# Softmax attention heads of a four-layer decoder: unrolled groups, 64-row score products in the two row halves of the array

### Which function is being tuned?

```python
q, k, v = (split_heads(x @ W) for W in (Wq, Wk, Wv))   # layers 0, 2 and 3; 16 heads of 8
score = jnp.einsum('bhqd,bhkd->bhqk', q, k) * scale    # float32; layers 0 and 3: causal mask
score = score - jnp.max(score, axis=-1, keepdims=True)
weights = jax.nn.softmax(score, axis=-1)
attn = jnp.einsum('bhqk,bhkd->bhqd', weights, v)
x = x + merge_heads(attn) @ Wo
```

### What does the change do?

`self_attention_heads` is kept for layer 1 under the name `square_heads`. The three softmax layers get `softmax_heads`, which has the following differences. All eight groups are written out, with no loop and no register. `kT` holds the keys once, without zeros, written by one ACT copy of 128 partitions in place of two of 64; the six memsets of `kT` are gone. A score product contracts over 64 rows at `tile_position` 0 or 64. In the transposed scores the products of the two halves follow each other, and the two mask products come behind them; the scores of narrow query tiles take heads of the same half together. The key stacks are made on POOL instead of DVE, ahead of the query stacks, and POOL splits group g+3 during group g. The exponentials, the row maxima, the shift, the products with the values and the order on PE stay as they were.

```diff
-        kT = sbuf("kT", [P, 3, 2, 2, SEQ], BF16)
+        kT = sbuf("kT", [P, 3, 2, SEQ], BF16)
...
+        def keys_on_pool(pool, g):
+            pool.wait_ge(pool_chain.handle, pool_chain.at(g * SPLIT))
+            if g >= 2:
+                pool.wait_ge(k_ps.handle, k_ps.at(g - 1))
+            stack_keys(pool, g % 2, parts, stack_k)
...
+        def pool_group(pool, g):
+            if g + 2 <= LAST:
+                keys_on_pool(pool, g + 2)
+            for u in range(U):
+                if u == 1 and g + 2 <= LAST:
+                    queries_on_pool(pool, g + 2)
+                if u == 2 and g + 1 <= LAST:
+                    take_v(pool, g + 1)
+                if 3 <= u < 3 + SPLIT and g + 3 <= LAST:
+                    split_on_pool(pool, g + 3, u - 3)
...
+        def scores(pe, g, i):
...
+            for n, h in enumerate(heads):
+                pair, half = divmod(h, 2)
+                out = core.bank[i % 2][:, n * width:(n + 1) * width]
+                last = pe.matmul(out, qT[rows_of(half), g % 3, pair, qt * P:(qt + 1) * P],
+                                 kT[rows_of(half), g % 3, pair, 0:width], start=True, stop=not cfg.causal,
+                                 tile_position=(half * STACK, 0))
+                if cfg.causal:
+                    last = pe.matmul(out[:, width - P:width], core.ident_bf, core.mask_q, start=False, stop=True)
+            last.then_inc(s_done.handle, 1)
+
+        def scores_T(pe, g, u):
...
+            for half in range(2):
+                last = pe.matmul(core.bank[2 + 2 * (u % 2) + half][:, 0:SEQ - q_from],
+                                 kT[rows_of(half), g % 3, pair, kt * P:(kt + 1) * P],
+                                 q2T[g % 2][rows_of(half), pair, q_from:SEQ], start=True, stop=not cfg.causal,
+                                 tile_position=(half * STACK, 0))
+            for half in range(2 if cfg.causal else 0):
+                last = pe.matmul(core.bank[2 + 2 * (u % 2) + half][:, 0:P], core.ident_bf, core.mask_k,
+                                 start=False, stop=True)
+            last.then_inc(st_done.handle, 1)
...
+        def copy_keys(act, g):
+            act.wait_ge(k_ps.handle, k_ps.at(g + 1))
+            act.copy(kT[:, g % 3, :, :], transposed(7)).then_inc(k_ready.handle, 1)
...
+                for g in range(GROUPS):
+                    tensor_group(pe, g)
+                output_T(pe, LAST)
...
-        self_attention_heads(core, cfg, qk, v, attn)
+        (square_heads if cfg.kind == "square" else softmax_heads)(core, cfg, qk, v, attn)
```

More of the change, by code:

```diff
@@ L354, in self_attention_project, with square_heads @@
     chain.close(counts["chain"])
-def self_attention_heads(core, cfg, qk, v, attn):
+def square_heads(core, cfg, qk, v, attn):
     nc, sig = core.nc, core.sig
@@ L843, in self_attention_heads, with softmax_heads, sbuf, score_steps @@
     dve_chain.close(CHAINED + (GROUPS * SHIFT_CHAINED if softmax else 0))
+def softmax_heads(core, cfg, qk, v, attn):
+    nc, sig = core.nc, core.sig
+    stack_k, stack_q, k_ps, q_ps = sig("sa_stack_k"), sig("sa_stack_q"), sig("sa_k_ps"), sig("sa_q_ps")
+    k_ready, q_ready = sig("sa_k"), sig("sa_q")
+    s_done, max_done, shift = sig("sa_scores"), sig("sa_max"), sig("sa_shift")
+    q2_ps, q2_ready, st_done = sig("sa_q2_ps"), sig("sa_q2"), sig("sa_scores_T")
+    exp_done, pv_done = sig("sa_exp"), sig("sa_pv")
+    o_copied, o_ps, o_done = sig("sa_o_copied"), sig("sa_o_ps"), sig("sa_o_done")
+    pool_chain, dve_chain, filled = sig("pool_chain"), sig("dve_chain"), sig("sa_filled")
+    inv_done, v_ready = sig("sa_inv"), sig("sa_v")
+    first_k, first_q = sig("sa_first_stack_k"), sig("sa_first_stack_q")
+    SPLIT, SHIFT_CHAINED = 4, 3
+    U = 2 * TPB
+    S = 12 if cfg.causal else 16
+    QUERY_PARTS = PARTS + 1
+    LAST = GROUPS - 1
+    EARLY = 4
+    TURN_AT = U - EARLY // 2
+    OUTPUT_AT, KEYS_AT, QUERIES_AT = 1, 2, 4
+    with ExitStack() as ctx:
+        def sbuf(name, shape, dt=F32):
+            return ctx.enter_context(nc.sbuf_tensor(f"{cfg.name}_{name}", shape, dt))
+        stack = [sbuf(f"stack{i}", [P, TPB, SLOTS, STACK], BF16) for i in range(2)]
+        parts = sbuf("parts", [P, 3, TPB, SLOTS, DH], BF16)
+        rest = sbuf("rest", [P, TPB, SLOTS, DH])
+        first_parts = sbuf("first_parts", [P, 3, TPB, SLOTS, DH], BF16)
+        first_rest = sbuf("first_rest", [P, TPB, SLOTS, DH])
+        v_now = [sbuf(f"v_now{i}", [P, TPB, GH, 32]) for i in range(2)]
+        kT = sbuf("kT", [P, 3, 2, SEQ], BF16)
+        qT = sbuf("qT", [P, 3, 2, SEQ], BF16)
+        q2T = [sbuf(f"q2T{i}", [P, 2, SEQ], BF16) for i in range(2)]
+        maxes = sbuf("maxes", [P, TPB, GH])
+        shift_rest = sbuf("shift_rest", [P, TPB, GH])
+        probs = [sbuf(f"probs{i}", [P, GH, SEQ]) for i in range(2)]
+        oT = sbuf("oT", [P, SEQ])
+        inv = sbuf("inv", [P, TPB, GH])
+        def score_steps():
+            steps = []
+            for qt in range(TPB):
+                width = (qt + 1) * P if cfg.causal else SEQ
+                heads = [[h] for h in range(GH)] if width > BANK // 2 else [[half, 2 + half] for half in range(2)]
+                steps += [(qt, some, width) for some in heads]
+            return steps
+        def first_query(kt):
+            return kt * P if cfg.causal else 0
+        def steps_at(g, u):
+            if u >= TURN_AT:
+                return [(g + 2, i) for i in range(2 * (u - TURN_AT), 2 * (u - TURN_AT + 1))] if g + 2 <= LAST else []
+            first, last = [EARLY + n * (S - EARLY) // (TURN_AT - 1) for n in (u - 1, u)]
+            return [(g + 1, i) for i in range(first, last)] if g + 1 <= LAST else []
+        def rows_of(half):
+            return slice(half * STACK, (half + 1) * STACK)
+        def transposed(bank):
+            return core.bank[bank][:, :].bitcast(BF16).rearrange("p (a s) -> p a s", a=2)
+        def split_step(engine, n, g, parts, rest):
+            src = qk[:, g, :, :].rearrange("p t (s d) -> p t s d", d=DH)
+            h, m, lo = parts[:, 0], parts[:, 1], parts[:, 2]
+            if n == 0:
+                return engine.tensor_copy(h, src)
+            if n == 1:
+                return engine.tensor_tensor(rest[:, :, :, :], src, h, ALU.subtract)
+            if n == 2:
+                return engine.tensor_copy(m, rest[:, :, :, :])
+            return engine.tensor_tensor(lo, rest[:, :, :, :], m, ALU.subtract)
+        def stack_keys(engine, p, parts, done):
+            h, m, lo = parts[:, 0], parts[:, 1], parts[:, 2]
+            for i, part in enumerate((h, h, h, m, m, lo)):
+                engine.tensor_copy(stack[p][:, :, GH:SLOTS, i * DH:(i + 1) * DH], part[:, :, GH:SLOTS, :])\
+                      .then_inc(done.handle, 1)
+        def stack_queries(engine, p, parts, done):
+            h, m, lo = parts[:, 0], parts[:, 1], parts[:, 2]
+            engine.memset(stack[p][:, :, 0:GH, SHIFT:SHIFT + 3], 0.0).then_inc(done.handle, 1)
+            for i, part in enumerate((h, m, lo, h, m, h)):
+                engine.tensor_copy(stack[p][:, :, 0:GH, i * DH:(i + 1) * DH], part[:, :, 0:GH, :])\
+                      .then_inc(done.handle, 1)
+        def split_on_pool(pool, g, n):
+            if n == 0 and g >= 2:
+                pool.wait_ge(stack_k.handle, stack_k.at((g - 1) * PARTS))
+                pool.wait_ge(stack_q.handle, stack_q.at((g - 1) * QUERY_PARTS))
+            if n > 0:
+                pool.wait_ge(pool_chain.handle, pool_chain.at((g - 1) * SPLIT + n))
+            split_step(pool, n, g, parts, rest).then_inc(pool_chain.handle, 1)
+        def keys_on_pool(pool, g):
[3 more added lines that the diff above has]
+            stack_keys(pool, g % 2, parts, stack_k)
+        def queries_on_pool(pool, g):
+            if g >= 2:
+                pool.wait_ge(q2_ps.handle, q2_ps.at(g - 1))
+            stack_queries(pool, g % 2, parts, stack_q)
+        def take_v(pool, g):
+            if g >= 2:
+                pool.wait_ge(pv_done.handle, pv_done.at((g - 1) * TPB))
+            pool.tensor_copy(v_now[g % 2][:, :, :, 0:DH], v[:, g, :, :].rearrange("p t (h d) -> p t h d", d=DH))\
+                .then_inc(v_ready.handle, 1)
+        def pool_group(pool, g):
[8 more added lines that the diff above has]
+                    split_on_pool(pool, g + 3, u - 3)
+        def transpose_stacks(pe, p, slot, done):
+            for pair in range(2):
+                for t in range(TPB):
+                    last = pe.transpose(transposed(7)[:, pair, t * P:(t + 1) * P],
+                                        stack[p][:, t, slot + 2 * pair:slot + 2 * pair + 2, :], core.ident_bf)
+            last.then_inc(done.handle, 1)
+        def keys_T(pe, g):
+            if g == 0:
+                pe.wait_ge(first_k.handle, first_k.at(PARTS))
+            else:
+                pe.wait_ge(stack_k.handle, stack_k.at(g * PARTS))
+            if g in (1, 2):
+                pe.wait_ge(q_ready.handle, q_ready.at(g))
```

(209 more changed lines are left out.)

### What does the profiler show before the change?

One profiled execution on the slowest core, in us unless ns is written; L12 is line 12 of the kernel. 1 busy time (PEld: TensorE's weight loads), 2 busy tenths in 40 slices (PEclk: granted clock), 3 DMA queues, 4 the chain that ended last, 5 costly groups with the idle time before them and its releaser, 6 DMA issues. The chain is left out here.

```text
span 1170.6 us, 17153 instructions
## 1 busy us (share of the span) xinstructions
PE 815.3 (70%) x5453; PEld 494.1 (42%) x5506; DVE 660.4 (56%) x1838; ACT 526.6 (45%) x738; POOL 256.4 (22%) x472
## 2 busy tenths in 40 slices
PE   3598837796337878999958888734489877446650
PEld 1355424633123348577832332322245544346640
DVE  5777566503765444211268787388676736636753
ACT  3466613220149843432135766423267643128850
POOL 0423026000133011000032220110232103165442
PEclk9799979599669998899968999875699998677875
DMA  7000000000000001011000000000000000435512
GB/s 273 1 2 1 1 1 1 0 1 1 0 1 1 0 1 37 28 36 36 9 1 1 1 0 1 1 0 1 0 1 2 1 1 1 145 79 135 172 37 65
DMA packets 20475, 31.42 MB, mean 27 GB/s; under 512 B 2676, under 2 KB 11892, under 8 KB 20056
## 3 DMA queue, kind: packets, MB, share of 16 engines
q1 hardware_dynamic: 18424, 26.50, 7.0%
q0 software_dynamic: 1984, 4.07, 1.7%
HBM read 27.48 MB, written 3.08 MB: 26 GB/s over the span
## 5 line engine op out<-in xcount | busy, mean ns | idle before, releaser
L637 ACT ACTIVATE l_attn_probs<-psum 128x1024 f32<-128x1024 f32 (+3 forms) x256 | 195.9, 786 | 106.4 <-PE psum L568 65.9
L670 DVE TENSOR_REDUCE l_attn_maxes<-psum 128x1 f32<-128x512 f32 (+2 forms) x320 | 189.3, 631 | 63.0 <-PE psum L545 39.3
L541 PE MATMUL psum<-l_attn_kT,l_attn_qT 128*128 (+4 forms) x366 | 108.2, 341 | 18.1 <-DVE l_attn_maxes L670 12.1
L501 PE MATMUL psum<-ident_bf,l_attn_stack 128*128 128x128 bf16 x704 | 60.1, 235 | 79.2 <-DVE l_attn_stack L458 54.5
L583 PE MATMUL psum<-l_attn_probs,l_attn_v_now 128*32 128x512 f32 (+3 forms) x1024 | 105.6, 485 | 5.7 <-DVE l_attn_probs L708 4.5
L564 PE MATMUL psum<-l_attn_q2T,l_attn_kT 128*128 128x512 bf16 (+3 forms) x358 | 94.7, 326 | 3.1 <-ACT l_attn_probs L637 1.2
L138 POOL TENSOR_TENSOR rstd<-var_eps,minus_half 128x4 f32<-128x4 f32 x24 | 24.6, 1023 | 307.3 <-DVE var_eps L124 307.3
L644 ACT COPY l_attn_kT<-psum 64x1024 bf16<-64x1024 bf16 (+1 forms) x64 | 64.4, 1006 | 60.6 <-PE psum L501 59.5
L501 PEld LDWEIGHTS psum<-ident_bf,l_attn_stack 128*128 128x128 bf16 x704 | 46.6, 105 | 98.3 <-issue 79.2
L146 PE MATMUL psum<-constants,x_normed 128*128 128x128 f32 x96 | 30.2, 461 | 79.7 <-DVE x_normed L129 79.7
L156 ACT COPY x_normed_T<-psum 128x512 f32<-128x512 f32 x24 | 14.0, 585 | 127.7 <-PE psum L146 127.7
(11 more groups left out here) (317 smaller groups left out, 1648.7 us busy)
## 6 DMA issues: line engine op xcount, KB each, us to landing
l_ffn_w_up<-in_l_up SPq DMA_DIRECT2D x31, 256.0 KB, 3.6
l_ffn_w<-in_l_w SPq DMA_DIRECT2D x16, 256.0 KB, 2.8
l_ffn_w_down<-in_l_down SPq DMA_DIRECT2D x31, 129.0 KB, 3.8
w_l_ffn<-in_l_ffn SPq DMA_DIRECT2D x1, 1474.0 KB, 15.7
constants<-in_consts SPq DMA_DIRECT2D x1, 1366.0 KB, 7.0
l_ffn_y<-l_ffn_answers SPq DMA_DIRECT2D x2, 512.0 KB, 4.7
w_context<-in_context SPq DMA_DIRECT2D x1, 792.0 KB, 11.4
w_l_ffn<-in_l_ffn SPq DMA_DIRECT2D x1, 768.0 KB, 16.3
```

The costliest lines, as they stand in the source:

```text
L501: last = pe.transpose(transposed(bank)[:, pair, t * P:(t + 1) * P], stack[p][:, t, slot + 2 * pair:slot + 2 * pair + 2, :], core.ident_bf)
L541: last = pe.matmul(out, queries_of(g, h // 2, slice(qt * P, (qt + 1) * P)), keys_of(g, h % 2, h // 2, slice(None), slice(0, width)), start ...
L637: act.activation(probs[kt % 2][:, 2 * pair:2 * pair + 2, q_from:SEQ], src, ACT.Exp if softmax else ACT.Square, scale=cfg.scale).then_inc(e ...
L670: dve.tensor_reduce(maxes[:, qt, h:h + heads], core.bank[i % 2][:, 0:heads * width].rearrange("p (h w) -> p h w", h=heads), AXIS.X, ALU.ma ...
```

### What were the times without the change?

| what | value |
|---|---|
| time, median of 3 runs (lowest to highest) | 1171.35 us (1170.91 to 1173.07) |
| the profiled execution: time, span | 1172.58 us, 1170.6 us |
| mean granted clock of PE | 0.846 of 2.4 GHz |
| busy PE, weight loads | 815.3 us (70%), 494.1 us (42%) |
| busy DVE, ACT, POOL | 660.4 us (56%), 526.6 us (45%), 256.4 us (22%) |
| exponentials and squares (L637), ACT | 195.9 us, 256 instructions |
| row maxima (L670), DVE | 189.3 us, 320 instructions |
| scores (L541) and transposed scores (L564), PE | 108.2 us and 94.7 us |

### Did it help?

Change in run time: +3.1%.

The changed kernel takes 1206.9 us (median of 4 runs, 1206.22 to 1207.76), the kernel before, measured beside it, 1171.13 us: a ratio of 1.0306, 95% interval 1.0287 to 1.0325. It is 3% slower; the forecast was 3% faster. The profiled execution took 1206.22 us, its span is 1204.4 us.

What follows compares the result with a forecast made beforehand. PE was taken as nearest its limit in the softmax layers' steady groups. Savings of 19 us (pairs), 3 (layer 2's scores), 8 (written-out groups) and 3 (key copy) sum to 33: 1171 - 33 = 1138 us, between 1118 and 1161.

Steps and rivals of the forecast that it cites:

- The two halves stream side by side: Score products on PE: both row halves stream at the same time; if one after the other, about 1160 us.
- One of each pair of transposed products (two heads, one in each half) hidden, 19 us of it counted, and 3 us for layer 2's scores: Softmax layers' PE: 1.1 us per causal group, 1.8 in layer 2, about 32 us, 60% counted; plain scores gain little.
- The strongest way to a slower kernel: PE: half-array/full-array changes drain it, 256 score products a layer cost up to 0.39 us, giving 1203 us; slower 0.09.
- Written-out groups 8 us, one key copy 3 us: Softmax layers: 0.7 us for four looped groups in three layers; key copy 2.04 to about 1.02 us, once per layer.
- A full granted clock throughout: Steady groups of softmax layers: PE busy 96.3 of 108 us (layer 2), 75.5 of 84 (layer 3), at full granted clock.

Runs made afterwards that it cites:

- run 64: Not a run's label: part of "had run 64-row scores", where PE executed 64-row scores in the changed kernel plus 58 extra opening products, 1201.19 us.

### Why was the prediction wrong?

The main cause is the change of shape on PE. In each group of four heads PE makes the plain scores for the row maxima and the transposed scores for the exponential; in the causal layers a mask product over all 128 rows adds the mask to each. There each plain score product over 64 rows is followed by a mask product over 128 rows, and each step from one shape to the other costs PE about 0.10 us: score and mask of 128 columns start 0.16 us apart, where products of one shape start 0.055 us apart. With the score products alone put back to 128 rows the kernel took 1160.7 us instead of 1206.9. With the mask products left out, so that these layers attend to later positions too, it took 1143.4 us with 64 rows and 1156.4 with 128: without the masks the 64-row form is the faster one.

- **The two halves stream side by side: right.** Two products of 512 columns were under way together and took 0.39 us, no longer than one. Layer 2, which has no masks, fell from about 15.8 us a steady group to 14.6; 0.35 us of that came with the written-out groups, 0.44 from the pairs of transposed scores and 0.46 from the plain scores. The pairs were to save 1.8 us of PE time a group there, of which 60% was counted: that share was too high.
- **One of each pair of transposed products (two heads, one in each half) hidden, 19 us of it counted, and 3 us for layer 2's scores: the step that failed.** The sum took from PE what the pairs save and left every other product at its streaming time. It even named the full-array mask that stands between any two plain scores, but only as a reason why they would not overlap, not as a cost. A causal group has 48 steps into or out of the 64-row shape. Four of them, from the products with the values into a pair, replace steps from one shape to another that were there before; 44 x 0.105 = 4.6 us, less the 1.1 us of the pairs, adds 3.5 us of PE time to a group by this count. In one steady group of the changed kernel, and in one with 128-row products, the trace has (window, its length, then the busy time of PE, weight loads, DVE, ACT and POOL):

```profile
83.91:98.96 15.05, 14.78 (x127) 6.94 (x125) 9.01 (x20) 7.84 (x11) 5.38 (x18) 1.00 0.01 1
85.41:97.84 12.43, 11.51 (x126) 6.79 (x126) 8.64 (x19) 8.72 (x12) 5.38 (x18) 1.00 0.01 1
```

PE is busy 3.27 us longer and idle 0.65 us less (0.27 against 0.92), so the group is 2.62 us longer. With 64 rows for the transposed scores alone 12 new steps are left; the count gives 1.3 - 1.1 = 0.2 us, and the group grew by 0.14 us.

- **The price could be read before the change.** The products with the values use four tiles of 32 columns. In the timeline of PE of the kernel before, layer 3, such a product starts 0.15 us behind a 128-column mask, and not 0.055. These products are also float32, and no run separates the two; but the price is the same:

```profile
898.35 0.22 PE L568 MATMUL psum<-mask_k_bf,ident_bf 128*128 128x128 bf16 x1
898.50 0.43 PE L583 MATMUL psum<-l_attn_probs,l_attn_v_now 128*32 128x128 f32 x8
```

- **The strongest way to a slower kernel: that this change of shape costs, 1203 us.** That was the mechanism and nearly the time (1206.9), but slower was given a chance of 0.09, and that the time came so near is luck. It was sized as each score product's whole duration, in all three layers, with a third exposed; it is about 0.10 us at each step between shapes, most of it exposed (2.6 of 3.5 us a group), and layer 2 hardly has such steps. The Trainium skill has the rule, in "TensorEngine Tiling (Array Packing)", Key Properties: changing the tiling mode drains TensorE. The traces agree in that each such change cost time, about 0.10 us.
- **Written-out groups 8 us, one key copy 3 us: about right for the groups, not shown for the copy.** With 128-row products the rest of the change took 11.5 us off (1172.2 to 1160.7). Between the second and the last group of the three layers that is 6.9 us, near the 8. But that kernel still copied the keys twice, so that its sum lies near 11 is in part luck, and what the single copy (1.01 instead of 2.04 us) gave the kernel was not measured apart. No transpose of the stacks waited for POOL's key stacks in the steady groups.
- **A full granted clock throughout: wrong in the openings.** The sum took the full clock of the steady groups for the whole stage. In layer 0 of the changed kernel the clock stayed at 0.50 (the 1.2 GHz level) until about 64 us, with PE busy for 17.9 of the 18 us from 46 us on, mostly with 64-row scores and masks; in the kernel before it rose at about 45 us. Openings and first groups lost 17 us over the three layers, part of which is the shape cost again, since the steps cost their 0.11 us at this clock too (starts 0.22 us apart instead of 0.11). With extra 128-row products in the opening the clock rose to 1.00 at 34 us, but fell back at about 44 us once the 64-row scores ran, and the time fell by 5.7 us only. Layer 2's first group was slow at 0.50 without any mask (16.5 us, then 14.6). In the three kernels with 64-row plain scores the clock came up, or came back, 9 to 14 us after the first group's row maxima were done, in each softmax layer; in the four with 128-row plain scores, the kernel before among them, it was up from at the latest 6 us after them (in layer 0 of two of these it had risen at 43 to 44 us and fallen once more, for 3.4 us). So the late clock goes with the 64-row plain scores and is a second, smaller part of the loss; how much of the 17 us it is alone was not separated, and why the clock fell there is open.

What is shown by runs: that the 64-row products cost 46 us, that the masks between them are needed for most of that (13 us faster without them, 46 us slower with them), and that it goes with the plain scores (64 rows for the transposed scores alone: 1159.5 us). That the cost of a step is the weight load which can no longer run ahead is read from the trace (behind a change of shape the 0.10 us load starts together with its product, and at the 0.50 clock the load took 0.10 us and the step 0.11 us, hardly more) and was not tested apart.

### What carries over to other kernels?

Before a product is packed into part of the array, count the steps between shapes that its place in PE's order makes, and take the price of one from any place of the trace where shapes already change. In this kernel packing paid where products of one shape stood together (layer 2, and the causal layers without their masks: 1143.4 us against 1156.4), and lost where a full-array product stood between each two: 44 new steps of about 0.10 us a causal group outweighed 1.1 us saved.

### What did the runs show of the hardware?

- A step between a 64-row and a 128-row product cost about 0.10 us of PE, at the full clock (starts 0.16 us apart instead of 0.055) and at the half clock (0.22 instead of 0.11) alike; a step from a 128-column mask to a float32 product of 32-column tiles cost as much (0.15 us); a step from one half of the rows to the other cost nothing visible (six 128-column products within 0.38 us).
- With one shape, 32 mask products of 128 columns in each of the 16 causal groups cost the kernel only 4.4 us in all; between 64-row products they cost 63.5 us.
- A PE that the profile shows as busy does not always keep its granted clock: with the extra products it fell from 1.00 to 0.50 at about 44 us, when PE had run 64-row scores alternating with full-array masks, and stack transposes, and was busy for 3.71 of the 4 us before; it came back at about 61 us. In the kernel with 128-row products throughout it fell once in layer 0 as well, from 50.1 to 53.5 us.
